# The alignment's wave without GpSimd, value sums in two halves, and stated bounds in the chase

**Profile.** One profiled execution on the slowest core, in us unless ns is written; L12 is line 12 of the kernel. 1 busy time (PEld: TensorE's weight loads), 2 busy tenths in 40 slices (PEclk: granted clock), 3 DMA queues, 4 the chain that ended last, 5 costly groups with the idle time before them and its releaser, 6 DMA issues. The chain is left out here.

```text
span 2681.8 us, 40085 instructions
## 1 busy us (share of the span) xinstructions
PE 1924.2 (72%) x12493; PEld 1394.2 (52%) x12493; DVE 1143.6 (43%) x3226; ACT 819.2 (31%) x2452; POOL 741.8 (28%) x1401
## 2 busy tenths in 40 slices
PE   4975899948996789998348440003599985997796
PEld 3324799944443435555347310003599973444696
DVE  3575111134565587774542469603311114565111
ACT  2531111100674347774101121121011111774132
POOL 0120222211552004443014167521122221552121
PEclk8996899978898889998569775556699996898698
DMA  4012899950000132220237431001699961001595
GB/s 150 24 40 79 312 331 324 328 177 1 11 14 10 64 101 59 64 64 9 79 124 269 141 53 23 15 6 38 226 347 323 324 224 56 11 13 48 210 344 196
DMA packets 246771, 350.65 MB, mean 131 GB/s; under 512 B 35063, under 2 KB 198296, under 8 KB 245813
## 3 DMA queue, kind: packets, MB, share of 16 engines
q1 hardware_dynamic: 227509, 311.25, 35.4%
q0 software_dynamic: 18784, 36.08, 4.0%
q10 hardware_dynamic: 320, 1.44, 0.3%
HBM read 290.25 MB, written 47.22 MB: 126 GB/s over the span
## 5 line engine op out<-in xcount | busy, mean ns | idle before, releaser
L1071 PEld LDWEIGHTS banks<-e_xt,w 128*128 128x128 f32 x3488 | 415.7, 195 | 7.2 <-issue 1.2
L1071 PE MATMUL banks<-e_xt,w 128*128 128x128 f32 x3488 | 416.1, 278 | 1.0 <-DMA w<-in_L_ffn_w_dram 1.0
L1084 PE MATMUL banks<-w,XN 128*128 128x256 f32 x1744 | 397.3, 380 | 0.0
L1084 PEld LDWEIGHTS banks<-w,XN 128*128 128x128 f32 x1744 | 322.8, 190 | 39.3
L1123 ACT ACTIVATE XN<-banks 128x512 f32<-128x512 f32 x180 | 107.5, 597 | 654.8 <-PE banks L1071 654.8
L1044 POOL DMA_INDIRECT expert_results<-XN,dest x121 | 119.6, 989 | 587.5 <-DVE XN L1162 480.6
L1040 POOL DMA_INDIRECT XN<-expert_rows,source x121 | 117.7, 973 | 387.8 <-POOLq L767 218.7
L1911 DVE TENSOR_REDUCE s_part_max<-banks 128x1 f32<-128x512 f32 (+1 forms) x320 | 189.5, 633 | 58.6 <-PE banks L1845 58.2
L2337 PE MATMUL banks<-t_CRP,XT 128*128 128x256 bf16 x48 | 9.2, 321 | 270.5 <-DVE XT L2422 270.5
L1149 DVE COPY e_xt<-banks 128x128 f32<-128x128 f32 x194 | 47.3, 286 | 350.6 <-PE banks L1062 350.6
L1942 ACT ACTIVATE s_PT<-banks 128x512 f32<-128x512 f32 (+3 forms) x384 | 172.9, 492 | 70.0 <-PE banks L1869 62.8
(11 more groups left out here) (426 smaller groups left out, 3519.4 us busy)
## 6 DMA issues: line engine op xcount, KB each, us to landing
w<-in_L_ffn_w_dram SPq DMA_DIRECT2D x156, 1024.0 KB, 7.6
w<-in_L_ffn_W_dram SPq DMA_DIRECT2D x38, 1024.0 KB, 8.8
w<-in_L_ffn_w_dram SPq DMA_DIRECT2D x48, 512.0 KB, 4.6
expert_rows<-XN SPq DMA_DIRECT2D x5, 2048.0 KB, 8.1
XN<-expert_results SPq DMA_DIRECT2D x16, 512.0 KB, 6.6
XT<-expert_results SPq DMA_DIRECT2D x12, 512.0 KB, 8.4
s_QS<-q_parts SPq DMA_DIRECT2D x96, 64.0 KB, 2.7
s_KS<-k_parts SPq DMA_DIRECT2D x96, 64.0 KB, 2.8
```

The costliest lines, as they stand in the source:

```text
L1071: ins = nc.tensor.matmul(ps[:, H_OUT + par * 2 + f // 4, f % 4 * P:(f % 4 + 1) * P], w1[:, u, k, f * P:(f + 1) * P], xt[:, par, k, :], sta ...
L1084: ins = nc.tensor.matmul(ps[:, Y_OUT[par], 0:D], hT[:, par, f, :], w2[:, u, f, :], start=(f == 0), stop=(f == fc - 1))
```

**Timings so far.**

| what | value |
|---|---|
| median of 3 runs (lowest, highest) | 2689.17 us (2687.63, 2689.19) |
| profiled execution: its time, its span | 2683.54 us, 2681.8 us |
| mean granted clock of TensorE | 0.834 of full speed |
| busy over the span: TensorE, VectorE, ScalarE, GpSimd | 72%, 43%, 31%, 28% |
| first and last step of the wave start at | 1566.7 and 1701.4 us |
| last copy of the chase starts at: ScalarE, GpSimd | 1833.4 and 1839.7 us |
| VectorE idle ahead of the first members (L2416) | 98.15 us |
| exponentials of attention 1, and of attention 3, start from and to | 671.1 to 830.0, and 2281.4 to 2440.7 us |

**Computes.**

```python
def _dtw_cost(D):
    row0 = jnp.cumsum(D[0])
    def row_step(prev_row, d_row):
        first = d_row[0] + prev_row[0]
        def col_step(left, inp):
            d_ij, up, diag = inp
            r = d_ij + jnp.minimum(jnp.minimum(up, left), diag)
            return (r, r)
        _, rest = lax.scan(col_step, first, (d_row[1:], prev_row[1:], prev_row[:-1]))
        row = jnp.concatenate([first[None], rest])
        return (row, row)
...
def step(carry, _):            # _backtrack, L steps
    i, j, done = carry
    cd = jnp.where((i > 0) & (j > 0), R[jnp.maximum(i - 1, 0), jnp.maximum(j - 1, 0)], BIG)
    cu = jnp.where(i > 0, R[jnp.maximum(i - 1, 0), j], BIG)
    cl = jnp.where(j > 0, R[i, jnp.maximum(j - 1, 0)], BIG)
    choice = jnp.argmin(jnp.stack([cd, cu, cl]))
    ni = jnp.where(choice <= 1, i - 1, i)
    nj = jnp.where((choice == 0) | (choice == 2), j - 1, j)
...
contrib = small[i_idx] * valid[:, None].astype(small.dtype)
expanded = jnp.zeros((T_large, d), dtype=small.dtype).at[j_idx].add(contrib)
```

```python
scores = jnp.einsum('bhqd,bhkd->bhqk', q, k) / jnp.sqrt(jnp.float32(HD))
...
attn = jax.nn.softmax(scores, axis=-1)
ctx = jnp.einsum('bhqk,bhkd->bhqd', attn, v)
```

**Change tried.** GpSimd's differences are gone. The ring is of 32 rows, and TensorE computes the differences of eight rows at a time (four, three and two at the end) into PSUM, by a matmul of the rows with the identity and one with the negated identity; ScalarE takes their signs from PSUM, now in two instructions. The sum over the first 128 context rows and that over the last 26 are issued one unit apart. In the chase every loaded register carries stated bounds, each sequence has a semaphore of its own, and VectorE makes the members of sequence 0 without waiting for sequence 1.

```diff
     sign_made = semaphore("sign_made")
     table_made = semaphore("table_made")
     tail_chased = semaphore("tail_chased")
-    chased = semaphore("chased")
+    chased = [semaphore(f"chased{i}") for i in range(2)]
     member_made = semaphore("member_made")
     column_in = semaphore("column_in")
     tail_cleared = semaphore("tail_cleared")
@@ -1384,7 +1384,7 @@
                 if n >= HG * NG + W_AFTER and (n - W_AFTER) % (HG * NG) == 0:
                     order.append(("out", (n - W_AFTER) // (HG * NG) - 1))
             spare_bank = len(order)
-            order += [("none", 0)] * (SUM_LAG + 1)
+            order += [("none", 0)] * (SUM_LAG + 2)
             order.append(("out", NT // HG - 1))
 
             def ring(k):
@@ -1432,19 +1432,21 @@
                             nc.tensor.transpose(ps[:, 4 + n % 2, g * P:(g + 1) * P], PN[n % 4][:, g * P:(g + 1) * P], ident[:, :])
                         nc.tensor.transpose(ps[0:TR, 6, i * P:(i + 1) * P], PN[n % 4][:, HG * P:HG * L], ident[:, :]).then_inc(turned, 1)
 
-                    def sums(t):
+                    def sums(t, last):
                         m, quad, i, b, c = place(HG * t)
-                        pe.wait_ge(turned_copied, at(turned_copied, (HG - 1) * (t + 1)))
-                        pe.wait_ge(rest_copied, at(rest_copied, t + 1))
-                        pe.wait_ge(tails_copied, at(tails_copied, t + 1))
-                        if t >= 1:
-                            pe.wait_ge(sums_copied, at(sums_copied, t))
-                        for last in (False, True):
-                            for g in range(HG):
-                                h = HG * quad + g
-                                lhs, rhs = (VT[:, b, h, :], PTT[t % 2][:, :]) if last else (VM[:, b, h, :], PT[t % 2][:, g, :])
-                                ins = nc.tensor.matmul(ps[32 * g:32 * g + 32, 7, :], lhs, rhs, start=not last, stop=last)
-                        ins.then_inc(pv, 1)
+                        if last:
+                            pe.wait_ge(tails_copied, at(tails_copied, t + 1))
+                        else:
+                            pe.wait_ge(turned_copied, at(turned_copied, (HG - 1) * (t + 1)))
+                            pe.wait_ge(rest_copied, at(rest_copied, t + 1))
+                            if t >= 1:
+                                pe.wait_ge(sums_copied, at(sums_copied, t))
+                        for g in range(HG):
+                            h = HG * quad + g
+                            lhs, rhs = (VT[:, b, h, :], PTT[t % 2][:, :]) if last else (VM[:, b, h, :], PT[t % 2][:, g, :])
+                            ins = nc.tensor.matmul(ps[32 * g:32 * g + 32, 7, :], lhs, rhs, start=not last, stop=last)
+                        if last:
+                            ins.then_inc(pv, 1)
 
                     def results(k, m):
                         free_ring(k)
@@ -1470,9 +1472,10 @@
                             continue
                         if 0 <= done - TURN_LAG < n_units:
                             turn(done - TURN_LAG)
-                        t, i = divmod(done - SUM_LAG, HG)
-                        if i == HG - 1 and 0 <= t < n_sets:
-                            sums(t)
+                        for last in (False, True):
+                            t, i = divmod(done - SUM_LAG - last, HG)
+                            if i == HG - 1 and 0 <= t < n_sets:
+                                sums(t, last)
 
                 @block.vector
                 def _(dve):
@@ -1553,7 +1556,7 @@
                         t, i = divmod(done - TURN_LAG, HG)
                         if i == HG - 1 and 0 <= t < n_sets:
                             copy_rest(t)
-                        t, i = divmod(done - SUM_LAG, HG)
+                        t, i = divmod(done - SUM_LAG - 1, HG)
                         if i == HG - 1 and 0 <= t < n_sets:
                             copy_sums(t)
...
             cost_by_step = a["dtw_cost"][:, 0:NC * NF * W].rearrange("b (k s w) -> b k s w", k=NC, w=W)
             signs_of_row = a["dtw_signs"].rearrange("b (k r w) -> b r k w", k=NC, w=2 * W)
...
-            sections = [(0, 32), (32, 64), (64, 96), (96, P), (P, 160), (160, NSTEP - 1)]
+            spans = [(l, l + 8) for l in range(0, 160, 8)] + [(160, 164), (164, 167), (167, NSTEP)]
             sign_steps = [(0, 48), (48, 80), (80, 112), (112, 144), (144, 160), (160, NSTEP)]
             sign_rows = [(0, 32), (32, 64), (64, 96), (96, P), (P, 144), (144, L)]
             with ExitStack() as own:
@@ -2226,11 +2229,11 @@
 
                 flat_cost = tmp("CD", [P, NF * W])
                 CD = flat_cost[0:LN, :].rearrange("p (s w) -> p s w", w=W)
-                ND = tmp("ND", [LN, 32, 2, W])
+                minus = tmp("minus", [LN, LN])
                 SG = tmp("SG", [LN, NF, 2, W], BF16)
                 flat = tmp("CC", [P, 6144])
-                R = tmp("R", [LN, 4, W + 1])
-                M = tmp("M", [LN, 4, W])
+                R = tmp("R", [LN, 32, W + 1])
+                M = tmp("M", [LN, 32, W])
                 aa = tmp("aa", [P, 2 * B])
                 CRP = tmp("CRP", [P, 3, B, D], BF16)
                 normalise(X, XN, True, 1e-5)
...
 
+                    def entry(table, l, col):
+
+                        return eng.value_load(table[l:l + 1, col]).with_bounds(min_val=0, max_val=S)
+
                     eng.wait_ge(table_made, at(table_made, 1))
                     copy(HC[:, b, L - 1:L], column[:, S:S + 1])
-                    e = eng.value_load(to_column[2][32 * b + TAIL - 1:32 * b + TAIL, S:S + 1])
+                    e = entry(to_column[2], 32 * b + TAIL - 1, slice(S, S + 1))
                     for l in reversed(range(L - 1)):
                         ins = copy(HC[:, b, l:l + 1], column[:, bass.ds(e, 1)])
                         if l == P:
@@ -2266,14 +2273,15 @@
                         if l == P - 1:
                             eng.wait_ge(table_made, at(table_made, 2 + b))
                         if l >= P:
-                            e = eng.value_load(to_column[2][32 * b + l - P:32 * b + l - P + 1, bass.ds(e, 1)])
+                            e = entry(to_column[2], 32 * b + l - P, bass.ds(e, 1))
                         elif l:
-                            e = eng.value_load(to_column[b][l:l + 1, bass.ds(e, 1)])
-                    ins.then_inc(chased, 1)
+                            e = entry(to_column[b], l, bass.ds(e, 1))
+                    ins.then_inc(chased[b], 1)
 
                 with nc.Block() as block:
                     @block.scalar
                     def _(act):
+                        nc.scalar.mul(minus[:, :], ident[0:LN, 0:LN], -1.0)
                         for k in range(KD):
                             ins = nc.scalar.activation(SQ[:, k, :], XT[:, k, :], ACT.Square)
                         ins.then_inc(squares, 1)
@@ -2303,15 +2311,14 @@
                             fetch(g)
                         nc.scalar.copy(by_row[0:32, 4 * S:6 * S].rearrange("p (i n) -> p i n", n=512),
                                        ones[0:32, :].unsqueeze(1).broadcast_to([32, 4, 512])).then_inc(tail_cleared, 1)
-                        for s0, s1 in sections:
-                            for l in range(s0, s1, 8):
-                                act.wait_ge(row_free, at(row_free, 3 + l + 8))
-                                nc.scalar.activation(SG[:, l:l + 8, :, :].rearrange("p s i w -> p (s i w)"),
-                                                     ND[:, l % 32:l % 32 + 8, :, :].rearrange("p s i w -> p (s i w)"),
-                                                     ACT.Sign).then_inc(sign_made, 1)
-                        act.wait_ge(row_free, at(row_free, 3 + NSTEP))
-                        nc.scalar.activation(SG[:, NSTEP - 1, :, :].rearrange("p i w -> p (i w)"),
-                                             ND[:, 8, :, :].rearrange("p i w -> p (i w)"), ACT.Sign).then_inc(sign_made, 1)
+                        nc.scalar.copy(SG[:, 0, 1, :], ones[0:LN, 0:W])
+                        for i, (s0, s1) in enumerate(spans):
+                            n = s1 - s0
+                            act.wait_ge(row_free, at(row_free, i + 1))
+                            for j in range(2):
+                                ins = nc.scalar.activation(SG[:, s0 + j:s1 + j, j, :],
+                                                           ps[0:LN, 2 * (i % 2) + j, 0:n * W].rearrange("p (s w) -> p s w", w=W), ACT.Sign)
+                            ins.then_inc(sign_made, 1)
                         chase(act, nc.scalar.copy, 0)
 
                     @block.tensor
@@ -2326,6 +2333,17 @@
                                 ins = nc.tensor.matmul(ps[0:rows, m, :], ones[:, 0:rows], SQ[:, k, cols], start=False, stop=(k == KD - 1))
                             ins.then_inc(pe_out, 1)
 
+                        for i, (s0, s1) in enumerate(spans):
+                            n, q = s1 - s0, s0 % 32
```

(47 more changed lines are left out.)

**After the run.** The edit saved 1.1% of the run time.

The changed kernel takes 2660.15 us (median of 4 runs, 2657.47 to 2663.04) against 2689.18 us before (4 runs, 2687.63 to 2694.7): a ratio of 0.9889 with a 95% interval of 0.9871 to 0.9906, about 29 us less. Its profiled execution has a span of 2661.3 us against 2681.8. The two traces differ by 20.5 us only, because the profiled execution of before, 2683.5 us, was quicker than all four timed ones, and that of after, 2663.0 us, was the slowest of its four.

What follows compares the result with a forecast made beforehand. Three places were each held to bound the end: wave on VectorE, GpSimd's chase, attentions' wait for row maxima. 2689 - 16 + 1 - 33 - 2 - 12 = 2627, stated as 2631 us, 8 in 10 between 2612 and 2655.

Steps and rivals of the forecast that it cites:

- the wave: Alignment's 169-step chain on VectorE: without GpSimd's differences every scan near 342 ns, 16 us less, with 1 us back at the end.
- the value sums: Attentions: sums cut in two let scores through earlier on TensorE, 6 us less in each attention, 12 in all.
- the chase: 153 dependent steps, GpSimd's ending last: stated bounds drop register operation and checks, 0.2 to 0.27 us a step, 33 us less.
- the members: Sequence 0's members made while GpSimd still chases: 2 us less.
- the 2223 ns of the forecast: Longest of GpSimd's copies in the chase before the change, cited as VectorE's work holding those copies up at times.
- the tail: End of the wave: last span of two rows, matmuls then two signs, a little later than before, 1 us back.
- the way to the other side: Checks stay, matmuls' buffer release holds VectorE up, later half-sums cost 16 us: ends at 2698 us; slower given 0.02.

**Why the prediction was wrong.**

The kernel became faster, 2689 to 2660 us, as was forecast, but by half of what was: 2631 us was predicted, and 2660 lies above the range's end of 2655. Two steps failed: the wave was 28 us dearer than forecast and the value sums 19 us, while the chase and the members gave 13 us more than was asked of them. By these numbers either miss alone would have stayed inside the range (2641 or 2632 us); it took both.

**Main cause of what was measured.** The bounds stated on the chase's registers shorten the chase by 44 us, and two other parts of the change give 20 of it back: the wave through TensorE costs 13 us and the halved value sums 7 us. The first two are shown by total times: the bounds alone in the kernel before took 2649.3 us beside 2691.8, and the changed kernel with the old wave took 2647.2 instead of 2660.2. The third is shown by the stage: with the sums in one block the two attentions took 158.9 and 159.4 us instead of 162.7 and 162.9, and the kernel 2653.9.

**The chase (the walk back along the path, one dependent load and copy a step), forecast 33 us less: right in mechanism, the size too small.** The step was said to lose the long register operation, the check, the load's own check and some gaps, 0.2 to 0.27 us. Just these went, and a step fell by 0.29 us, from 0.82 (not the 0.80 of the forecast) to 0.53. The operations themselves were about 0.16 + 0.02 + 0.02 us. The other 0.09 us is what is left over, as the load (295 to 292 ns) and the copy (185 to 184 ns) stayed as they were; I read it as time between the queue's instructions that goes with each of them. So even the upper end of the forecast, 41 us, was short: it was 44.

**The members of sequence 0 made ahead, forecast 2 us less: 3.8 us** from the last copy to the last members (7.8 to 4.0). In the kernel of before with the bounds alone the 7.8 us stayed. GpSimd's chase was no longer for it, 80.8 us with the members ahead and 81.1 without, though one copy took 2.10 us beside the members' scan (from 1813.15 and 1812.98 us in the trace of after); the 2223 ns of the forecast stand beside a scan of VectorE's too (from 1739.57 and 1739.53 us in that of before).

**The wave (the 169 steps of the cost table), forecast 15 us less: this step failed; it was 12.8 us more.** The forecast took GpSimd's differences out of VectorE's way, 16 us less, let TensorE's matmuls run beside the steps, and gave 1 us back at the end. The half on VectorE was right: without GpSimd's differences beside it every scan takes 343 ns instead of 443, and with TensorE out of the way (half of its matmuls left out, or its clock kept up) the 168 steps take 118.7 and 118.8 us instead of 134.7. The scan's 100 ns come and go with GpSimd's differences (with them put back the median was 443 ns again), while the minimum of each step took 218 ns in both traces, though a difference of GpSimd's runs beside it in the one of before (from 1601.35 us beside a minimum from 1601.30); why the one is held up and the other is not was not shown. What failed is the step that TensorE's matmuls run beside it: they were never priced. Four fp32 matmuls of 512 columns take 3.4 us at the granted clock of 1.00 and 6.8 at 0.50, and VectorE makes the eight rows in 5.65. The price at 1.00 stood in the trace of before, where such matmuls start 0.86 us apart just ahead of the wave. At 1585.9 us, after 1.31 us of idle time, the granted clock fell to 0.50 and stayed there, so TensorE ran at 6.83 us for eight rows, held VectorE up through the ring for 9.2 us, and started its last matmul 20 us after the last scan's start. Only then could the last signs be made: the tail for which the forecast gave 1 us was 19.7 us longer than before, against 6.9 us less from first to last scan. Two runs show that it is TensorE's work and its clock together: with half the matmuls at the same half clock the kernel took 2630.3 us, and with all of them and the clock held at 1.00 by filling 2637.3. The profile of before held a warning, if no proof, as TensorE had nothing to do there: its granted clock is 0.52 from 1573 to 1700 us. With clocks of 1.00 and 0.50 in one trace, both rates had to be priced.

**The value sums, forecast 12 us less in both attentions: this step failed too; it was 7.4 us more.** ScalarE's idle time of 39 us an attention was read as the effect of one block of sums on TensorE that only had to be cut in two to give 6 us back. But TensorE sets the pace there: in the sets from 745 to 761 us it has a single idle time of 0.16 us a set, before the change and after. So there was next to nothing to give back, and cutting adds work. The block of sums and the first scores behind it, before the change:

```profile
751.42 1.06 PE L1446 MATMUL banks<-a1PT,a1VM 128*32 128x512 f32 x8
752.31 1.04 PE L1446 MATMUL banks<-a1PTT,a1VT 104*32 104x512 f32 x8
753.28 0.44 PE L1412 MATMUL banks<-a1mrow,a1ones_b 128*128 128x308 bf16 x2
...
760.42 1.07 PE L1446 MATMUL banks<-a1PT,a1VM 128*32 128x512 f32 x8
```

and the two halves after it:

```profile
747.16 1.06 PE L1447 MATMUL banks<-a1PT,a1VM 128*32 128x512 f32 x8
748.16 0.43 PE L1412 MATMUL banks<-a1mrow,a1ones_b 128*128 128x308 bf16 x2
...
749.94 1.06 PE L1447 MATMUL banks<-a1PTT,a1VT 104*32 104x512 f32 x8
750.94 0.44 PE L1412 MATMUL banks<-a1mrow,a1ones_b 128*128 128x308 bf16 x2
...
756.40 1.06 PE L1447 MATMUL banks<-a1PT,a1VM 128*32 128x512 f32 x8
```

A set of four units took 9.00 us and takes 9.24. The block took 1.86 us up to the next scores (751.42 to 753.28), and the halves take 1.00 us each, 0.14 more; the four units between took 7.14 us and take 7.24, 0.10 more. Over 16 sets 0.24 us makes 3.8 us, which is the 3.8 and 3.6 us of the two attentions. ScalarE's idle time follows from that pace: it stalls in two units of a set (1.18 us at 750.2 and 0.71 at 753.0) where it stalled in one (1.31 us at 755.3). That the halving costs is shown by the run with one block; why a switch between scores and sums costs some 0.1 us stays open.

**The range, 2612 to 2655 us.** It let each term shrink, but gave no term the other sign. Held-up buffers and dearer attentions were named as the way to the other side, at 2698 us with the checks staying; two of those three came, though the sums cost 0.24 us a set and not 0.5. The 2698 us are not worked out in the forecast; with 16 us for the sums and the members' 2 us off, its terms give 2703. With the wave at +13 and the attentions at +7 beside the chase's 44 and the members' 4 us the sum is 2689 - 28 = 2661, beside the measured 2660.

**What to carry to other kernels.**

When work moves to another engine, price it there at that engine's own rate and compare with the time that the old engine left for it: here four fp32 matmuls had 5.65 us, which is enough at a granted clock of 1.00 (3.4 us) and not at 0.50 (6.8 us). Before a run shows the granted clock of the new stretch, count with both. With the clock held up by filling, the same new wave was worth having: 2637.3 us against 2647.2 with the old one. In a chain of register loads and dependent accesses, look at the queue's register operations and checks: stating bounds there took a third of each step (0.82 to 0.53 us) and 42 us of 2692, with an edit at three loads. And try the parts of a change apart: the bounds alone (ratio 0.9843) beat all of it (0.9889).

**What the runs showed of the hardware that was not expected.**

TensorE's granted clock did not come back in the wave by the engine being busy. After a group of the wave's matmuls and an idle time of 1.31 us the granted clock fell to 0.50 and stood there for 138 us, while the engine was busy in 137.6 of them with fp32 matmuls of 64 rows by 64 columns of weights. It stayed at 1.00 when eight bf16 matmuls of 128x128 stood between the groups, with idle times of about 0.2 us. The changed kernel's trace has two other places, where the clock did come back under work. Just ahead of the wave, after 5.2 us of idle time, the clock was at 0.50 from about 1551.6 us and back at 1.00 from 1555, with fp32 matmuls of 128 rows by 128 columns of weights (stretch, length, busy us of PE, PEld, DVE, ACT, POOL, granted clock, DMA share, GB/s):

```profile
1552.00:1555.00 3.00, 3.00 (x5) 1.02 (x4) 0.00 (x0) 1.03 (x6) 3.00 (x2) 0.50 0.00 0
1555.00:1558.00 3.00, 3.00 (x8) 1.34 (x7) 0.75 (x1) 0.21 (x1) 2.94 (x3) 1.00 0.00 0
```

And after 92 us of idle time bf16 matmuls, most of them of 128x128 weights, began at 1815.4; the clock was 0.50 up to 1821 and 1.00 from 1822. So neither fp32 nor the length of the idle time before is by itself what kept it low in the wave. The wave's matmuls differ from these in the shape of their weights, 64 by 64, but no run changed the shape alone, so the cause stays open, and so does whether the idle time or the wave's first matmuls brought the clock down.

Taking three queue instructions out of a step, about 0.20 us of their own time, shortened it by 0.29 us.
